# Cross-attention with the values of one batch beside the scores of the next, half a step off the projections

**Profiler page.** The page is one execution under the profiler, slowest core; times in us unless marked ns, Lnnn a source line. Parts: engine busy times, 40 slices in busy tenths (PEclk is TensorE's granted clock), DMA queues, the critical chain, the costliest instruction groups (busy, mean ns, idle before and its releaser), DMA issues. The chain is left out here.

```text
span 2518.9 us, 78087 instructions
## 1 busy us (share of the span) xinstructions
PE 2402.2 (95%) x30240; PEld 2157.3 (86%) x30240; DVE 1576.0 (63%) x4482; ACT 1332.3 (53%) x3106; POOL 767.6 (30%) x579
## 2 busy tenths in 40 slices
PE   4989999999999999999999999999978999999998
PEld 3779999999999999999999999999967777777776
DVE  8636666666666666666666666666655456645545
ACT  3336565565565655655656556555545434434342
POOL 5032333423324334233243332332412122211222
PEclk8999999999999999999999999999979999999999
DMA  4431212212112112121121221211221101111001
GB/s 138 150 118 60 80 54 62 74 54 74 61 61 71 58 61 75 56 75 58 61 75 54 68 68 54 80 56 61 71 98 55 42 10 51 50 50 50 0 34 51
DMA packets 80063, 162.42 MB, mean 64 GB/s; under 512 B 9476, under 2 KB 25860, under 8 KB 80004
## 3 DMA queue, kind: packets, MB, share of 16 engines
q1 hardware_dynamic: 80004, 161.59, 19.3%
HBM read 136.39 MB, written 25.17 MB: 64 GB/s over the span
## 5 line engine op out<-in xcount | busy, mean ns | idle before, releaser
L173 POOL TENSOR_TENSOR split_lo<-raw,split_hi 128x512 fp32r<-128x512 f32 x256 | 324.8, 1291 | 1115.2 <-DVE raw L157 1093.3
L962 PE MATMUL b_ps<-split_hi,wk_hi 128*128 128x256 f32 x1024 | 292.7, 286 | 10.3 <-PEq L198 10.3
L962 PE MATMUL b_ps<-wv_hi,split_hi 128*128 128x256 f32 x1024 | 294.4, 287 | 0.0
L962 PE MATMUL b_ps<-wv_lo,split_hi 128*128 128x256 f32 x1024 | 287.7, 281 | 0.0
L962 PE MATMUL b_ps<-wv_hi,split_lo 128*128 128x256 f32 x1024 | 287.5, 281 | 0.0
L962 PE MATMUL b_ps<-split_hi,wk_lo 128*128 128x256 f32 x1024 | 287.1, 280 | 0.0
L962 PE MATMUL b_ps<-split_lo,wk_hi 128*128 128x256 f32 x1024 | 286.7, 280 | 0.0
L677 ACT ACTIVATE b_sm<-b_sm,b_low 128x257 f32<-128x257 f32 x512 | 254.1, 499 | 40.5 <-DVE b_low L751 40.5
L686 ACT ACTIVATE b_sm<-b_sm,b_rinv 128x256 f32<-128x256 f32 x512 | 218.9, 499 | 90.1 <-DVE b_rinv L766 90.1
L173 POOL TENSOR_TENSOR split_lo_rest<-sums,split_hi_rest 128x512 fp32r<-128x512 f32 x192 | 263.0, 1401 | 0.0
L652 ACT COPY b_m<-b_ps 128x512 f32<-128x512 f32 x128 | 75.0, 586 | 314.3 <-PE b_ps L962 314.3
(11 more groups left out here) (205 smaller groups left out, 6445.7 us busy)
## 6 DMA issues: line engine op xcount, KB each, us to landing
raw<-ctx_dram SPq DMA_DIRECT2D x128, 514.0 KB, 4.1
b_mask_raw<-mask_dram SPq DMA_DIRECT2D x256, 64.2 KB, 1.9
raw<-x_scratch SPq DMA_DIRECT2D x16, 1024.0 KB, 6.0
a_x<-x_dram SPq DMA_DIRECT2D x8, 1024.0 KB, 5.2
b_qt<-q_scratch SPq DMA_DIRECT2D x64, 128.0 KB, 2.0
b_x<-x_dram SPq DMA_DIRECT2D x32, 256.0 KB, 4.4
x_scratch<-b_x SPq DMA_DIRECT2D x32, 256.0 KB, 2.0
out_dram<-raw SPq DMA_DIRECT2D x7, 1024.0 KB, 4.5
```

The costliest lines, as they stand in the source:

```text
L173: pool.tensor_tensor(w["x_lo"][par][i], w["x_sum"][i], w["x_hi"][par][i].bitcast(F32), ALU.subtract).then_inc(w["x_lo_done"], 1)
L962: last = pe.matmul(bank(i)[:, a, :], one[:, d, rows], two[:, d, :], start=(n < 4 and (a, d, k) == (0, 0, 0)), stop=((a, d, k) == (1, 1, 2) ...
```

**Old kernel.**

| what | value |
|---|---|
| median of three runs | 2521.83 us |
| the profiled execution | 2520.83 us, span 2518.9 us |
| mean granted TensorE clock | 0.984 of full speed |
| TensorE matmul busy | 2402.2 us, 95% |
| VectorE busy | 1576.0 us, 63% |
| ScalarE busy | 1332.3 us, 53% |
| GpSimd busy | 767.6 us, 30% |
| scores, matmuls | 92.1 us, 4096 |
| transposes, matmuls | 134.5 us, 1024 |
| values, matmuls | 98.4 us, 8192 |

**Reference program.**

```python
q = _split_heads(query @ Wq + bq)
k = _split_heads(key @ Wk + bk)      # 128 batches of 257 context rows
v = _split_heads(value @ Wv + bv)
scores = jnp.einsum('bhqd,bhkd->bhqk', q, k) / math.sqrt(DK)
scores = jnp.where(mask[:, None, :, :] == 0, jnp.float32(-1000000000.0), scores)
p = jax.nn.softmax(scores, axis=-1)
x = jnp.einsum('bhqk,bhkd->bhqd', p, v)
x = x.transpose(0, 2, 1, 3).reshape(query.shape[0], -1, D)
return x @ Wo + bo
```

**Modification.** In step p TensorE now runs values of batch 0 and scores of batch 1 of pair p - 1 in one stretch behind the first key product, the transposes of batch 1 behind the last key product, then values of batch 1 of pair p - 1 and scores of batch 0 of pair p in one stretch behind the first value product, and the transposes of batch 0 of pair p at the end of the step. The output projection goes ahead of the last value product. Values are written to columns 257 to 384 of their bank. VectorE, ScalarE and the waits follow this order; the casts of the context sums wait for their own sum, not for all seven, and the mask of a pair is made a step earlier.

```diff
+SUM_AT = {0: 1, 1: 2, 2: 3, 4: 4, 5: 5, 6: 6, 3: 7}
 def combined_high(act, w, p, par, n):
     i = ORDER[n]
-    act.wait_ge(w["x_done"], p * NP + (1 if n == 0 else NP))
+    act.wait_ge(w["x_done"], p * NP + SUM_AT[i])
...
+        AFTER = slice(KEYS, KEYS + P)
...
                 first_read(0)
-                exps(0)
-                norm(0)
-                exps(1)
+                exps(b1, 1, attend)
+                norm(b1, 1, attend)
                 first_block(0)
-                pt_out(0)
-                norm(1)
+                highs((0,))
+                pt_out(b1, 1, attend)
                 first_read(1)
-                highs((0,))
-                pt_out(1)
-                highs(range(1, NP))
+                exps(b2, 0, project)
+                norm(b2, 0, project)
                 first_block(1)
+                highs(range(1, 5))
+                pt_out(b2, 0, project)
+                highs(range(5, NP))
...
-                mask_rows(0)
+                mask_rows(b1, 1, attend)
+                out(b0, 0)
                 second_sum(0)
                 third_sum(0)
-                inverse(0)
-                mask_rows(1)
+                mask_next()
+                inverse(b1, 1, attend)
                 block_11(0)
-                combos((0,))
+                combos((0, 1))
                 block_10(0)
-                combos((1,))
-                inverse(1)
+                combos((2,))
                 block_01(0)
-                mask_next()
-                combos((2, 3))
-                out(0)
+                combos((3, 4, 5))
+                mask_rows(b2, 0, project)
+                out(b1, 1)
+                second_sum(1)
+                third_sum(1)
+                inverse(b2, 0, project)
+                quad_split()
+                block_11(1)
+                combos((6,))
                 quad_bias()
-                second_sum(1)
-                combos((4, 5))
-                third_sum(1)
-                combos((6,))
-                out(1)
-                block_11(1)
-                quad_split()
                 block_10(1)
                 block_01(1)
...
+                def outer_ready():
                     if not attend:
                         return
+                    pe.wait_ge(m1_out, p * 4)
+                    pe.wait_ge(bd_out, p * 4)
+                    pe.wait_ge(cd_out, p * 4)
+                    pe.wait_ge(pt_evac, b0 * 2 + 2)
+                    pe.wait_ge(masked, b1 * 4)
+                    wait(pe, o_done, b0)
+                    if par == 1:
+                        wait(pe, x2_done, p // 2 if isinstance(p, int) else loop[0])
+
+                def inner_ready():
+                    if project:
+                        pe.wait_ge(q_in[par], q_count())
+                        pe.wait_ge(m1_out, p * 4 + 2)
+                        pe.wait_ge(cd_out, p * 4 + 2)
+                        pe.wait_ge(bd_out, p * 4 + 2)
+                    if attend:
+                        pe.wait_ge(pt_evac, b1 * 2 + 2)
+                        pe.wait_ge(masked, b1 * 4 + 4)
+                        pe.wait_ge(o_done, b1)
...
-                product(0, 0, lambda: scores_ready(0))
-                scores(0)
-                product(0, 1)
-                product(0, 2, lambda: scores_ready(1))
-                scores(1)
-                product(0, 3)
-                product(0, 4)
-                product(0, 5)
-                transposes(0)
-                product(0, 6)
-                product(1, 0)
-                values(0)
-                product(1, 1)
-                transposes(1)
-                product(1, 2)
-                product(1, 3)
-                values(1)
-                product(1, 4)
-                product(1, 5)
-                product(1, 6)
+                product(0, 0, outer_ready)
+                if attend:
+                    values(0)
+                    scores(1 - par, 1)
+                for n in range(1, NP):
+                    product(0, n)
+                if attend:
+                    transposes(b1, 1)
+                product(1, 0, inner_ready)
+                if attend:
+                    values(1)
+                if project:
+                    scores(par, 0)
+                for n in range(1, NP - 1):
+                    product(1, n)
                 if attend and par == 0:
                     out_projection()
+                product(1, NP - 1)
+                if project:
+                    transposes(b2, 0)
```

More of the change, by code:

```diff
@@ L645, in step @@
             def step(p, par, attend=True, project=True, ahead=True):
+                b1, b2 = (p - 1) * 2 + 1, p * 2
                 def first_read(f):
@@ L669, in first_block, with exps @@
                         act.copy(out, bank(1)).then_inc(m1_out, 1)
-                def exps(h):
-                    if not attend:
+                def exps(b, h, there):
+                    if not there:
                         return
-                    b = (p - 1) * 2 + h
                     for g in range(C):
@@ L678, in exps, with norm @@
                                        scale=-1.0, accum_out=rsum[:, h, g:g + 1]).then_inc(exp_done, 1)
-                def norm(h):
-                    if not attend:
+                def norm(b, h, there):
+                    if not there:
                         return
-                    b = (p - 1) * 2 + h
                     act.wait_ge(inv_done, b + 1)
@@ L687, in norm, with pt_out @@
                     i.then_inc(norm_done, 1)
-                def pt_out(h):
-                    if not attend:
+                def pt_out(b, h, there):
+                    if not there:
                         return
-                    b = (p - 1) * 2 + h
                     for kc in range(2):
@@ L740, in step, with mask_rows @@
             def step(p, par, attend=True, project=True, ahead=True):
-                def mask_rows(h):
-                    if not attend:
+                b0, b1, b2 = (p - 1) * 2, (p - 1) * 2 + 1, p * 2
+                def mask_rows(b, h, there):
+                    if not there:
                         return
-                    b = (p - 1) * 2 + h
                     if h == 0:
-                        dve.wait_ge(mask_ready, p)
+                        dve.wait_ge(mask_ready, p + 1)
                     wait(dve, pt_mm, (b - 1) * 2)
@@ L759, in mask_next, with inverse @@
                                       ALU.mult).then_inc(mask_ready, 1)
-                def inverse(h):
-                    if not attend:
+                def inverse(b, h, there):
+                    if not there:
                         return
-                    b = (p - 1) * 2 + h
                     dve.wait_ge(exp_done, b * 4 + 4)
@@ L833, in combos, with out @@
                         combine(dve, w, p + 1, 1 - par, n)
-                def out(h):
+                def out(b, h):
                     if not attend:
                         return
-                    b = (p - 1) * 2 + h
                     at = (2 * (1 - par) + h) * S
                     dve.wait_ge(pv_mm, b + 1)
-                    dve.tensor_tensor(ot[:, :, at:at + S], ps[:, VALUES[h], 0:P].rearrange("p (g q) -> p g q", g=C),
+                    dve.tensor_tensor(ot[:, :, at:at + S], ps[:, VALUES[h], AFTER].rearrange("p (g q) -> p g q", g=C),
                                       w["v_last"][:, b, :].unsqueeze(2).to_broadcast([P, C, S]),
@@ L965, in product, with scores @@
                     last.then_inc(prod_mm, 1)
-                def scores_ready(h):
+                def outer_ready():
                     if not attend:
                         return
[L971 to L985, removed]
+                    pe.wait_ge(m1_out, p * 4)
[16 more added lines that the diff above has]
+                        pe.wait_ge(o_done, b1)
+                def scores(k, h):
                     for j in range(HG):
@@ L988, in scores, with transposes @@
                         for g in range(C):
-                            i = pe.matmul(ps[g * S:(g + 1) * S, SC[j], 0:KEYS], qt[r, 1 - par, g, h * S:(h + 1) * S],
+                            i = pe.matmul(ps[g * S:(g + 1) * S, SC[j], 0:KEYS], qt[r, k, g, h * S:(h + 1) * S],
                                           kt[r, g, h, :], start=True, stop=True)
                         i.then_inc(sc_mm, 1)
[L993 to L996, removed]
+                def transposes(b, h):
                     pe.wait_ge(norm_done, b + 1)
-                    pe.wait_ge(masked, p * 8)
+                    pe.wait_ge(masked, b * 4 + 4)
                     wait(pe, pt_evac, b * 2)
@@ L1006, in values @@
                 def values(h):
[L1008 to L1014, removed]
                     for g in range(C):
@@ L1018, in values @@
                                 f = g * P + j * DK
-                                i = pe.matmul(ps[j * DK:(j + 1) * DK, VALUES[h], g * S:(g + 1) * S],
```

(33 more changed lines are left out.)

**After the run.** The kernel now needs 1.1% less time.

The changed kernel takes 2492.14 us (2490.62 to 2495.05), against 2521.57 us before, timed again beside it: 0.9886 of the time, with a 95% interval of 0.9868 to 0.9903. That is 29.4 us less, where the forecast was 17. It lies at the very foot of the range of 2492 to 2517 us.

A forecast was written before the change was run, and what follows sets the result against it. The prediction took TensorE's own instruction stream in the cross-attention stage to set the time. Fewer changes of tile size, 13 us, and the shorter end of the stage, 4.2 us, gave 17 us off: 2505 us, range 2492 to 2517 us.

The forecast's parts named there:

- TensorE hardly waiting: Cross-attention stage: all traced TensorE waits under 30 us of a 2518.9 us span, so its own instruction stream changes the time.
- the end of the stage: Last cross-attention step attends to one batch rather than two, so the second batch's chain behind the first goes, 4.2 us.
- The price of the new changes of size: Two changes per pair from 128*32 values into 32*32 scores, taken at 0.1 us each; 0.2 us saved per pair, 13 us.
- this case: The two new changes per pair from values straight into scores are free; 26 us saved over 64 pairs.
- The copies between transposes and values: Path now over one product: two PSUM copies take 1.08 us against 1.4 us of starts, some 0.3 us left for handovers.
- The feared case: ScalarE reaches the copies one cast late, TensorE waits about 0.55 us in all 64 pairs; 2540 us; slower had chance 0.07.
- The direction: Whole kernel: faster by over 0.2%, chance 0.85; within 0.2% had 0.08.

**Why the prediction came out as it did.**

**The main cause.** TensorE has no spare time in the cross-attention, and the change takes passages between matmuls of different tile size out of its stream. Before, a pair of batches had scores (32*32 tiles) and values (128*32 tiles) in four stretches among the 128*128 products, eight changes of size; after, it has two stretches with three changes each. Scores and values by themselves cost the stream 0.84 and 0.89 us, together 1.53, 0.20 less. With only the values and the scores parted again by three product matmuls, and all else as changed, the kernel took 2517.54 us: 25.4 of the 29.4 us gained were gone, 0.20 us for each of 126 partings.

**TensorE's stream decides, and the waits stay small.** The forecast had TensorE hardly waiting, so that its own stream sets the time. This held. After the change TensorE's waits in this stage are single ones at its ends, the longest 10.5 us and 8.8 us, and the granted clock of the stage was 1.00 of full speed in both kernels. The finer waits and the new order of the other engines gave next to nothing by themselves: with them kept and the values and scores parted, 2.8 us were left against the kernel before, no more than the end of the stage gives.

**The price of the new changes of size was the term that was mis-sized.** The forecast took 0.1 us for a change from the gaps at the product's side (0.21 us into a block where a start costs 0.12, and 0.23 behind it). It took away four of these per pair and put in two, from the values straight into the scores, at the same 0.1, though no row showed one; so it came to 0.2 us per pair and 13 us. Measured were 0.40 per pair, two joined stretches at 0.20, and 25 us. Where the values went straight into the scores, the scores started 0.69 us behind the first values matmul, the same as the product had (0.70): the new change added nothing that the values' block had not taken before, and the product's 0.09 on the way in and 0.11 on the way back fell away whole. The forecast named this case, 26 us if the new changes are free, and didn't choose it.

That is so where both blocks stay whole; a change of size is not free as such. With the values halved around the scores, one more change in each stretch and no product in it, the kernel took 2516.46 us, 0.19 us for each added change: 0.09 for the cut in the values, 0.08 for a slower start behind the scores, 0.02 in the scores. With the values halved and three product matmuls between the halves, two more changes, it took 2532.25 us, 0.32 per stretch, nearly the product's 0.20 and the cut's 0.09. Where the scores are cut, it is more: 0.73 us for two added changes when the parted scores are also halved around three product matmuls, 1.30 for four with quarters of values and scores mixed. So no one price fits a change of size. What is paid is mainly the gap at the product's side and the fixed part of every block that is cut.

The Trainium skill, "TensorEngine Tiling (Array Packing)", Key Properties, says that a change of tiling mode drains TensorE. The trace is in line with it: matmuls of one size overlap, a product's last 0.28 us and start 0.12 apart, but at a change of size the next block starts only 0.07 us before the modelled end of the last (values from 899.90 for 0.76 us, scores at 900.59). The weight loads are held up as well: they start 0.12 us ahead of their matmuls inside the product, and with them at a change of size. How much of the gaps is the run-out and how much the load that is no longer hidden, no run here separates.

**The end of the stage.** The forecast had 4.2 us, because the last step attends to one batch rather than two. From the last product matmul to the last output of a batch it took 20.8 us before and 16.2 after, 4.6 us less. This held.

**The copies between transposes and values.** The feared case, ScalarE a cast late in every pair, 35 us, didn't come. Behind the four casts it was idle 0.68 us before the copies, and TensorE waited for copies twice in the whole run, 1.7 us, both times behind the last product.

**The time.** 2492.14 us was measured, 2505 forecast: the 12.9 us between them are nearly all the two new changes per pair, put in at 0.1 us each. The direction held and so did the path, TensorE's stream. The foot of the range is about what free new changes give, 26 and 4.2 us off; that the time fell 0.14 us inside it and not outside, with timings from 2490.62 to 2495.05 us, is luck.

**What to carry to other kernels.**

Where TensorE is the limit and goes to and fro between matmuls of different tile size, count how often its stream leaves the large matmuls and comes back, and compare starts: from the last large matmul before a block to the second one behind it, less its own starts. Join whole blocks so that there are fewer such stretches, even at the price of moving a dependency half a step; here each stretch less saved its two gaps whole, 0.20 us. Don't cut a block whose time hardly depends on its count: halving the scores cost 0.53 us on top of their 0.65, halving the values 0.09 on top of 0.69.

**What was not expected of the hardware.**

A block of 32*32 scores has almost no price per instruction: 8, 16 and 32 instructions took 0.56, 0.59 and 0.65 us to the next start, about 3.7 ns for each further one, while one of them lasts 0.39 us. In the trace the instructions of a block start in two groups of equal size, the second 0.24 us behind the first, and that is so for 8, 16 and 32 alike. So a score block cut by other work pays some 0.53 us again: with the scores cut in two and three more product matmuls ahead of the second half, the kernel took 2609.48 us, 92 us above the one whose scores were parted from the values but whole. With quarters of values and scores mixed, no product between, it took 2656.49 us, 164 us above the changed kernel, though each matmul is the same.

The Trainium skill, "TensorE: Matmul & The Clock Gate", Part 3: Packing small matmuls, gives the span of a packed block as one matmul's duration and about 4 ns for each further tile. This trace differs from it: by an estimate from that figure 16 tiles take 0.39 us and 15 times 4 ns, 0.45 us, where the block of 16 tiles lasted 0.72 us in the profile. A tile's matmul is two instructions here (16 in the kernel, 32 in the trace), so the slope is 3.7 ns for an instruction and 7.5 for a tile.

The change from products into the 128*128 transposes, which keeps the size, has no gap: 0.12 us from start to start after the change (897.40 to 897.52), as inside the product, though the element type changes there. On the way back there is one: the first product matmul behind the transposes holds the second for 0.20 us (898.31 to 898.51), against 0.22 behind the scores (901.24 to 901.46). So a slow return to the product is no sign of a change of size by itself.
